# Scaling attention outputs by the inverse row sums per token group in the shared stage, not per pair of heads

## What was changed

The products of attention are stored to `OTd` as they are, sums included (`store_heads`). For each group of 512 tokens, `load_sums` reads one row of sums per head from `OTd` (128 partitions x 64), VectorE inverts them (`invert_sums`), `store_sums` writes them to DRAM, and `load_o` reads them back broadcast over 16 rows per head into `osum` beside the outputs; VectorE multiplies (`scale_o`) before `o_columns`. Groups 0 and 1 have their sums loaded and inverted during the expert blocks, the others two groups ahead. The scaling of group 0 stands between its second and third hidden unit, that of a later group at the end of the group before. GpSimd's share of `heads`, its tiles and its constant are removed.

```diff
...
@@ -197,8 +197,6 @@
             if b < NBLK - 1:
                 self.slot_columns(b + 1)
             self.block_up(b, 1)
-            if b == 0:
-                self.heads(NPAIR - 1, 1)
             if b:
                 self.block_down(b - 1)
             if b == NBLK - 1:
@@ -208,8 +206,11 @@
                 self.gather_weights(b + 3)
             if b + 4 < NBLK:
                 self.load_slots(b + 4)
-            if b < 2:
-                self.heads(NPAIR - 1, b + 2)
+            if b in (10, 20):
+                self.load_sums(b // 10 - 1)
+            elif b in (13, 23):
+                self.invert_sums(b // 10 - 1)
+                self.store_sums(b // 10 - 1)
             if b == NBLK - 2:
                 self.load_rows(0)
                 self.load_rows(1)
@@ -229,6 +230,8 @@
                 self.shared_down(g - 1)
             if g < NG:
                 self.shared_up(g, 1)
+                if g == 0:
+                    self.scale_o(0)
                 self.o_columns(g)
                 self.shared_up(g, 2)
             if 1 <= g < NG:
@@ -238,12 +241,18 @@
             if g < NG:
                 if g + 1 < NG:
                     self.load_o(g + 1)
+                if g + 2 < NG:
+                    self.load_sums(g + 2)
                 self.shared_up(g, 3)
                 if g + 1 < NG:
                     self.group_columns(g + 1)
                 self.shared_up(g, 4)
                 self.shared_up(g, 5)
+                if g + 1 < NG:
+                    self.scale_o(g + 1)
                 if g + 2 < NG:
+                    self.invert_sums(g + 2)
+                    self.store_sums(g + 2)
                     self.load_rows(g + 2)
         self.end()
@@ -283,8 +292,6 @@
                 if r + 1 < NPAIR:
                     self.place_rows(r + 1)
                 self.load_operands(r, 3)
-            if kc >= 4 and r >= 1:
-                self.heads(r - 1, kc // 2 - 1)
         if r % 2 == 0 and r // 2 < NE and kc == 1:
             self.pack_expert(r // 2)
         if s % 2 and s // 2 < NBLK:
@@ -305,11 +312,9 @@
 
     def next_pair(self, r):
         if r >= 1:
-            self.heads(r - 1, 0)
+            self.store_heads(r - 1)
         self.load_operands(r, 0)
         self.load_operands(r, 1)
-        if r >= 2:
-            self.heads(r - 2, 3)
 
     def load_operands(self, r, i):
...
@@ -429,7 +438,7 @@
         Xs = dram("Xs", [NSLOT, D])
         Ys = dram("Ys", [NSLOT, D])
         OTd = dram("OTd", [NPAIR, P, GT])
-        Sd = dram("Sd", [2, 4 * GT])
+        Sd = dram("Sd", [2, 16 * GT])
         Md = dram("Md", [2, 32 * P])
 
         x_v = t["x"].rearrange("b s d -> (b s) d").rearrange("(g p j) d -> g p j d", p=P, j=4)
@@ -488,10 +497,7 @@
         WRb = [sbuf(B, f"WR{i}", [P, RAW]) for i in range(3)]
         WB0 = sbuf(B, "WB0", [P, 2 * RAW], F32R)
         accs = sbuf(B, "accs", [P, 2, GT])
-        asum = sbuf(B, "asum", [P, GT])
-        sq = sbuf(B, "sq", [P, HD])
-        mone = sbuf(B, "mone", [P, HD])
-        sbuf(B, "spare", [P, 2 * S - 3 * GT - 2 * HD])
+        sbuf(B, "spare", [P, 2 * S - 2 * GT])
         ptb = sbuf(B, "ptb", [P, NPT // 2, S])
         zero = sbuf(B, "zero", [P, D])
         rt = {n: sbuf(B, "r_" + n, [P, NT, NE]) for n in ("eq", "o1", "o2", "t", "pa", "pb")}
@@ -509,7 +515,9 @@
 
         C = ExitStack()
         OH, OL = (sbuf(C, n, [P, 2, GT], F32R) for n in ("OH", "OL"))
-        sbuf(C, "sparec", [P, 2048])
+        osum = sbuf(C, "osum", [P, 2, GT])
+        osm = sbuf(C, "osm", [P, GT // 8])
+        sbuf(C, "sparec", [P, 2048 - 2 * GT - GT // 8])
         WR = [sbuf(C, f"WR{i}c", [P, RAW]) for i in range(3)]
         WB = [sbuf(C, "WB0c", [P, 2 * RAW], F32R)]
         gath = sbuf(C, "gath", [P, 4, 2, D])
@@ -950,7 +958,7 @@
 
             def o_columns(self, g):
                 self.w.wait_ge("sdn", 4 * g)
-                self.w.wait_ge("oro", 32 * (g + 1))
+                self.w.wait_ge("odv", g + 1)
                 self.e.copy(OH[:, :, :], orow[:, :, :]).then_inc(sem["och"], 1)
 
             def shared_up(self, g, j):
@@ -1193,6 +1201,15 @@
                 self.e.tensor_tensor(CL[:, b % 2, :, :], ps[:, 0:2, :], CH[:, b % 2, :, :].bitcast(F32),
                                      ALU.subtract).then_inc(sem["scl"], 1)
 
+            def invert_sums(self, g):
+                self.w.wait_ge("osl", 32 * (g + 1))
+                self.e.reciprocal(osm[:, :], osm[:, :]).then_inc(sem["orc"], 1)
+
+            def scale_o(self, g):
+                self.w.wait_ge("oro", 32 * (g + 1))
+                self.w.wait_ge("osb", 32 * (g + 1))
+                self.e.tensor_tensor(orow[:, :, :], orow[:, :, :], osum[:, :, :], ALU.mult).then_inc(sem["odv"], 1)
+
             def o_columns(self, g):
                 self.w.wait_ge("sdn", 4 * g)
                 self.w.wait_ge("och", g + 1)
@@ -1302,7 +1319,6 @@
                 e.dma_start(tri[:, :], t["c_tri"]).then_inc(sem["c_r"], 16)
                 e.dma_start(crow[:, :], t["c_row"]).then_inc(sem["c_r"], 16)
                 e.memset(onesm[:, :], 1.0).then_inc(sem["ones"], 1)
-                e.memset(mone[:, :], -1.0).then_inc(sem["ones"], 1)
                 e.memset(zero[:, :], 0.0).then_inc(sem["zmem"], 1)
 
             def max_unit(self, n, bank=None):
@@ -1318,17 +1334,6 @@
                     self.w.wait_ge("mnh", r + 1)
                     e.tensor_tensor(mneg[:, k2, :, 1, :], m16[:, k2, :, :], mneg[:, k2, :, 0, :], ALU.subtract
                                     ).then_inc(sem["mnl"], 1)
-
-            def heads(self, r, i):
-                if i == 1:
-                    self.w.wait_ge("ones", 2)
-                    self.w.wait_ge("asd", 16 * (r + 1))
-                    self.e.tensor_tensor(sq[:, :], sq[:, :], mone[:, :], ALU.pow).then_inc(sem["rcp"], 1)
-                if i != 3:
-                    return
-                self.w.wait_ge("asb", 16 * (r + 1))
-                self.e.tensor_tensor(accs[:, r % 2, :], accs[:, r % 2, :], asum[:, :], ALU.mult
-                                     ).then_inc(sem["nrm"], 1)
 
             def pack_expert(self, x):
                 e = self.e
@@ -1582,27 +1587,9 @@
                                      Md[r % 2, 16 * P * hh:16 * P * (hh + 1)].rearrange("(l n) -> l n", l=2)
                                      ).then_inc(sem[f"mx{r % 2}"], 16)
 
-            def heads(self, r, i):
-
-
-                e = self.e
-                k = r % 2
-                if i == 0:
-                    self.w.wait_ge("sdw", 16 * r)
-                    self.w.wait_ge("acc1", r + 1)
-                    e.dma_start(sq[:, :], accs[HD:P:32, k, :]).then_inc(sem["asd"], 16)
-                elif i == 1:
-                    self.w.wait_ge("asb", 16 * (r - 1))
-                    self.w.wait_ge("rcp", r + 1)
-                    e.dma_start(Sd[k].rearrange("(p n) -> p n", p=P), sq[:, :]).then_inc(sem["sdw"], 16)
-                elif i == 2:
-                    self.w.wait_ge("nrm", r)
-                    self.w.wait_ge("sdw", 16 * (r + 1))
-                    e.dma_start(asum[:, :], Sd[k].rearrange("(q u n) -> q u n", q=4, u=1).broadcast_to([4, 32, GT])
-                                ).then_inc(sem["asb"], 16)
-                else:
-                    self.w.wait_ge("nrm", r + 1)
-                    e.dma_start(OTd[r], accs[:, k, :]).then_inc(sem[f"ox{k}"], 16)
+            def store_heads(self, r):
+                self.w.wait_ge("acc1", r + 1)
+                self.e.dma_start(OTd[r], accs[:, r % 2, :]).then_inc(sem[f"ox{r % 2}"], 16)
 
             def load_slots(self, b):
                 self.w.wait_ge("zero", 16 * NBLK)
@@ -1627,6 +1614,23 @@
                 self.w.wait_ge("ocl", g)
                 for c in range(2):
                     self.e.dma_start(orow[:, c, :], otd_v[g // 2, c, g % 2, :, 0:HD, :]).then_inc(sem["oro"], 16)
+                self.w.wait_ge("osw", 16 * (g + 1))
+                self.w.wait_ge("odv", g)
+                for c in range(2):
+                    self.e.dma_start(osum[:, c, :], Sd[g % 2].rearrange("(c q u n) -> c q u n", c=2, q=8, u=1)[c]
+                                     .broadcast_to([8, 16, GT])).then_inc(sem["osb"], 16)
+
+            def load_sums(self, g):
+                attention_over(self.w)
+                self.w.wait_ge("osw", 16 * g)
+                for c in range(2):
+                    self.e.dma_start(osm[64 * c:64 * c + 64, :], otd_v[g // 2, c, g % 2, :, HD, :]
+                                     .rearrange("h (q n) -> h q n", q=8)).then_inc(sem["osl"], 16)
+
+            def store_sums(self, g):
+                self.w.wait_ge("osb", 32 * (g - 1))
+                self.w.wait_ge("orc", g + 1)
+                self.e.dma_start(Sd[g % 2].rearrange("(p n) -> p n", p=P), osm[:, :]).then_inc(sem["osw"], 16)
 
             def load_res(self, g):
                 self.w.wait_ge("acc1", NPAIR)
```

(12 more changed lines are left out.)

## The program it belongs to

```python
xn = _layernorm(x)
# attention
Q, K, V = ((xn @ W + b).reshape(B, S, H, Hd) for W, b in ((Wq, bq), (Wk, bk), (Wv, bv)))
scores = einsum('bqhd,bkhd->bhqk', Q, K) * Hd**-0.5 + slopes[h] * (k - q)
attn = softmax(scores, axis=-1)
a = einsum('bhqk,bkhd->bqhd', attn, V).reshape(B, S, D) @ Wo + bo
# experts and shared expert
router = xf @ Wg; top_logits, idx = top_k(router, 2); w = softmax(top_logits) at idx
h = silu(einsum('tc,ech->eth', xf, W1)) * einsum('tc,ech->eth', xf, W2)
y = einsum('eth,ehc,te->tc', h, W3, w) + (silu(xf @ Ws1) * (xf @ Ws2)) @ Ws3
return x + a + y
```

## The kernel as it stood

| what | value |
|---|---|
| time, median of 3 runs | 2360.09 us (2354.2 to 2362.65) |
| span of the profiled execution | 2353.9 us |
| PE busy | 2316.8 us (98%) |
| DVE busy | 1978.7 us (84%) |
| ACT busy | 1709.7 us (73%) |
| POOL busy | 1012.1 us (43%) |
| idle before DVE's maximum reductions, whole span | 6.8 us for PE |
| one shared group, 2091 to 2118 us: PE / DVE / ACT / POOL busy | 27.00 / 15.19 / 8.89 / 12.90 us |
| one stretch of attention, 600 to 700 us: PE / DVE / ACT / POOL busy | 100.00 / 99.83 / 91.46 / 26.38 us |

### One profiled run, no edit

The page is one execution under the profiler, slowest core; times in us unless marked ns, Lnnn a source line. Parts: engine busy times, 40 slices in busy tenths (PEclk is TensorE's granted clock), DMA queues, the critical chain, the costliest instruction groups (busy, mean ns, idle before and its releaser), DMA issues.

```text
span 2353.9 us, 50539 instructions
## 1 busy us (share of the span) xinstructions
PE 2316.8 (98%) x19358; PEld 1543.2 (66%) x19358; DVE 1978.7 (84%) x2874; ACT 1709.7 (73%) x3276; POOL 1012.1 (43%) x1013
## 2 busy tenths in 40 slices
PE   7999999999999999999999999999999999999998
PEld 6875444444444444444444438999999989888998
DVE  7888999999999999999999966777777765555555
ACT  4447888888999999998999997777777753333332
POOL 2112556553225555454454334434343354455444
PEclk9999999999999999999999999999999999999999
DMA  8994544543224444343343335777777753344432
GB/s 295 375 338 173 169 155 161 165 145 99 81 83 131 125 123 136 114 128 118 121 127 109 108 96 192 241 240 236 242 236 247 233 174 108 108 129 125 123 108 90
DMA packets 189745, 383.07 MB, mean 163 GB/s; under 512 B 54164, under 2 KB 100756, under 8 KB 176292
## 3 DMA queue, kind: packets, MB, share of 16 engines
q1 hardware_dynamic: 151536, 219.17, 29.1%
q0 software_dynamic: 36880, 159.87, 21.3%
q10 hardware_dynamic: 1088, 0.79, 0.1%
HBM read 247.86 MB, written 140.31 MB: 165 GB/s over the span
## 4 chain that ended last, share of the span: by engine, by line
PE 65%; DVE 29%; issue 3%; ACT 2%; DMA 1%; SPq 0%; POOL 0%; DVEq 0%; POOLq 0%; ACTq 0%
PE ps L569 62%; DVE mx L1054 17%; DVE mx L1051 10%; PE ps L582 3%; DMA Md<-mT 1%; ACT ptb L889 0%; ACT pta L889 0%; ACT qkH L869 0%; DMA xr<-Xn 0%; DMA OPS<-Md 0%; DVE mT L1070 0%; SPq L1562 0%; DMA xt<-in_x 0%; DVE qkL L1041 0%; POOL rstd L1270 0%
## 5 line engine op out<-in xcount | busy, mean ns | idle before, releaser
L569 PE MATMUL ps<-OPS 54*128 54x512 f32 (+1 forms) x4096 | 734.7, 439 | 5.2 <-DMA OPS<-Md 2.4
L1054 DVE TENSOR_REDUCE mx<-ps 128x2 f32<-128x1024 f32 x620 | 734.2, 1216 | 5.7 <-PE ps L569 4.8
L569 PEld LDWEIGHTS ps<-OPS 54*128 54x128 f32 (+1 forms) x4096 | 366.3, 184 | 394.0 <-ACT pta L889 263.7
L889 ACT ACTIVATE pta<-ps 128x512 f32<-128x512 f32 x1024 | 549.7, 605 | 65.5 <-PE ps L569 56.8
L889 ACT ACTIVATE ptb<-ps 128x512 f32<-128x512 f32 x1024 | 544.9, 609 | 47.4 <-PE ps L569 38.8
L1051 DVE TENSOR_REDUCE mx<-ps 128x1 f32<-128x512 f32 x808 | 514.0, 677 | 2.1 <-PE ps L569 2.0
L569 PE MATMUL ps<-OPS,WB 128*128 128x256 f32 (+2 forms) x2364 | 384.5, 315 | 3.1 <-DVE VB L1181 1.5
L569 PEld LDWEIGHTS ps<-OPS,WB 128*128 128x128 f32 (+1 forms) x2364 | 332.3, 183 | 28.2 <-issue 3.9
L569 PE MATMUL ps<-pta,VB 128*32 128x192 f32 (+7 forms) x4520 | 324.7, 370 | 0.0
L569 PE MATMUL ps<-ptb,VB 128*32 128x512 f32 (+1 forms) x3064 | 296.9, 461 | 0.0
L1314 POOL TENSOR_SCALAR m<-m 128x16 f32<-128x16 f32 x64 | 16.9, 265 | 540.8 <-DVE m L1064 540.8
(11 more groups left out here) (172 smaller groups left out, 2867.5 us busy)
## 6 DMA issues: line engine op xcount, KB each, us to landing
OPS<-QKh SPq DMA_DIRECT2D x512, 64.0 KB
Xs<-zero POOLq DMA_DIRECT2D x71, 256.0 KB, 3.6
xr<-Xs SPq DMA_DIRECT2D x71, 256.0 KB, 5.3
Ys<-VB SPq DMA_DIRECT2D x71, 256.0 KB, 5.0
QKh<-qkH SPq DMA_DIRECT2D x16, 1024.0 KB, 7.3
QKl<-qkL SPq DMA_DIRECT2D x16, 1024.0 KB, 8.8
OPS<-QKl SPq DMA_DIRECT2D x256, 64.0 KB
asum<-Sd SPq DMA_DIRECT2D x64, 256.0 KB
```

What stands on the lines that cost most here:

```text
L569: return self.e.matmul(o, l, r, start=start, stop=stop)
L889: self.e.activation(pt(m)[:, half * GT:(half + 1) * GT], ps[:, score_bank(n), :], ACT.Exp).then_inc(sem["exp"], 1)
L1054: self.e.reduce_max(mx[:, r % 2, hh, i, :], ps[:, bank - 1:bank + 1, :], AX.X).then_inc(sem["mxred"], 2)
```

## Forecast, written ahead of the run

In attention the prediction watched VectorE, kept busy nearly without a gap by maximum reductions. From 2360.1 us it took 2.1 at the expert entry and added 2.1 in shared group 0, other terms 0: 2360 us, range 2354 to 2367.

## Measured

New time over old: 0.9971, so close to no change.

The changed kernel takes 2353.07 us (median of 10 runs, 2351.43 to 2355.39) against 2360.14 us (10 runs, 2354.2 to 2365.26): ratio 0.9971, 95% interval 0.9962 to 0.998. It is about 7 us faster. The runs before spread over 11 us, those after over 4 us.

The account below looks back on a forecast made before the run.

Parts of the forecast that it names:

- the entry wait: Entry to the expert blocks: TensorE's 2.12 us wait behind GpSimd's wait for broadcast sums vanishes, -2.1 us.
- Attention: about 0 us: 64 pairs of heads: the work removed is not on VectorE's path and shortens no maximum reduction, about 0 us.
- Shared stage, group 0: +2.1 us: Group 0's scaling is on the path: 1.23 us plus about 0.9 us of lost overlap, +2.1 us.
- Later groups: 0 us: 15 later shared-stage groups: scaling and short reciprocal absorbed in VectorE's 3.77 us idle stretch, 0 us.
- The strongest case for a slower kernel: Sums late or slack short, TensorE waits some 1.2 us in 16 groups: 2379 us; slower by over 0.3% given 0.09.

## Looking back

### Why the prediction was wrong

The forecast was 2360 us (2354 to 2367) and no change; measured were 2353.07 us and a ratio of 0.9971 (0.9962 to 0.998). The steps one by one:

**The step that failed: the size of the entry wait.** The forecast gave the entry to the expert blocks 2.1 us: before, GpSimd stood there waiting for the broadcast sums of the last pair of heads, with the split of a weight block queued behind, and TensorE waited for that split. The wait was rightly named and is the main cause of the measured gain, but it is worth about 7 us. With only that multiplication and the store behind it moved two blocks later in the old kernel, the time was 2353.22 us against 2360.17 us. With only the last pair's chain (power, multiplication, three transfers) put back into the changed kernel, the time was 2360.81 us against 2359.45 us for the old kernel. So taking the wait away gives the gain, and bringing it back takes the gain away.

**What the 7 us consist of.** The forecast priced the idle time of TensorE alone. The clock belongs to it. The table cuts the profiles at the same products: the entry to the expert blocks from the last 18 products ahead of the wait to the next 18 behind it, the entry to the shared stage from the last hidden unit's products to the output projection (us).

| kernel | entry to the expert blocks | TensorE's wait in it | granted clock behind it | entry to the shared stage |
|---|---|---|---|---|
| old | 9.25 | 2.12 | 1.00 | 14.84 |
| old, multiplications and stores moved behind the row maxima | 14.29 | 5.26 | 0.50 for a time | 14.81 |
| old, last pair's multiplication two blocks later | 6.85 | none | 1.00 | 14.83 |
| changed | 6.87 | none | 1.00 | 16.84 |
| changed, last pair's old chain put back | 10.92 | 2.27 | 0.50 for a time | 16.82 |

Against 6.87 us the wait costs 2.4 us in the first row, 7.4 us in the second and 4.1 us in the last. Of the 7.4 us, 5.26 are idle time and 2.0 of the other 2.2 are products that ran for the most part at half clock (1.2 GHz) behind it: 5.30 us up to the next weight block, against 3.30 us in the changed kernel. The second row is from a run of 2360.75 us, near the median of its kernel and of the old one; the last is from the quickest run of its kernel, 2357.77 us, 3.0 us below the median. The clock of the timed runs points the same way: beside the experiments the old kernel was timed 43 times, and 33 of these runs had a mean granted clock of 0.996 or 0.997, as had all 11 with the last pair's chain put back, while 10 of 12 with the multiplication moved two blocks later had 0.998 or 0.999.

**Why it read as 2.1 us.** The forecast took the term from one execution and set it against the median of others. The profiled execution had a span of 2353.9 us; with the 1.8 us by which a run's time exceeded its span in the changed kernel, that is about 2355.7 us, while the median was 2360.09 us. The table of the profile held both numbers, and the 4 us between them should have raised the question where a usual execution spends them. That profile had the shortest wait of the three, no fall of the clock behind it, and a mean granted clock of 0.999, which one of the 43 later runs reached. That a usual execution loses 7.4 us here is seen in one profile only; the two undoing experiments agree with it.

**What is left of the sum.** The changed kernel also pays 2.0 us at the entry to the shared stage, so 7.4 us less there and 2.0 us more here give 5.4 us of the 7.1 measured. The other 1.7 us are inside the interval of about 2 us to either side and are not assigned: the first 160 us, which the change does not touch, were 1.3 us shorter in the profile after, and so they were in the old kernel with the multiplication moved (162.11 us to the first fold of the maxima, against 163.51 us before and 162.23 us after).

**What makes the wait long and uneven.** The 256 KB broadcast of the last pair was issued at 1431.5 us in the old kernel, beside two weight gathers from GpSimd. The queues in 1428 to 1440 us of that profile (packets, MB, share of the 16 engines):

```profile
q0 software_dynamic: 270, 2.14, 52.1%
q1 hardware_dynamic: 939, 0.92, 25.0%
```

From issue to the multiplication 7.2 us passed there (1431.50 to 1438.75), 7.6 us in the changed kernel with the chain put back (1429.68 to 1437.28), and 10.7 us in the profile with the 5.26 us wait (1431.32 to 1442.04). The Trainium skill's page "DMA: Bandwidth & Descriptors", section "Queues, rings and completion order", says that each DMA engine takes turns, packet by packet, between the queue rows that have work; both queues were busy in the stretch above, which fits, but no run here changed the gathers: that they lengthen the broadcast is argued and not shown.

**The spread is not all of it the wait.** The old kernel's runs lay between 2354.2 and 2365.26 us, the changed one's between 2351.43 and 2355.39 us. But kernels without the wait had long runs too: with the multiplication moved two blocks later, 2 of 12 took 2359.5 and 2359.7 us, and with the old transfers in the changed kernel, 1 of 10 took 2359.63 us. What made these long is open.

**Attention: about 0 us, borne out within 2 to 3 us.** The forecast said that taking GpSimd's power and multiplication and two transfers per pair out makes nothing faster. (It counted one transfer too few: sums to a tile, tile to DRAM and the broadcast back all go.) The 1,024-column reductions took 1215 ns in the median against 1214 before. With the old transfers of the sums put back in the changed kernel the time was 2353.7 us, 0.6 us above it, inside the interval. The profiles agree: between the first and the last fold of the maxima lie 1223.6 to 1225.3 us in the three forms of the old kernel, all chains in place, and 1223.5 to 1224.7 us in the changed kernel and its four variants. By time alone a small gain stays possible: with the last pair's chain back the ratio was 1.0006 (0.9997 to 1.0015), and since that kernel also pays the 2.0 us of the shared stage, up to about 2.7 us from the other 63 pairs would fit (an estimate: 2.0 us and the 0.7 us below 1). A second cause that I looked for after the result fell too: moving the multiplication and the output store behind the row maxima more than halved the queue's wait for them, 91.2 us to 42.5 us, and the ratio was 0.9996 (0.9988 to 1.0005).

**Shared stage, group 0: +2.1 us, right in the trace, and sometimes more.** The scaling took 1.22 us where 1.23 was forecast, and TensorE's wait for OL grew from 0.93 to 2.95 us, by 2.0 us. An xr transfer that came 0.7 us sooner, ahead of this entry, gave part of it back, so the two profiles differ by 1.3 us from the expert blocks to the shared groups. The clock that the forecast left out acts here too. In the changed kernel with its store put later and in the one with the old transfers added, the granted clock fell to half behind waits of 2.94 and 3.18 us, and the entry took 17.97 and 18.25 us, 3.1 and 3.4 us more than the 14.84 us before. With the scaling cut to 8 of 512 columns TensorE's wait was 2.11 us, and the clock fell as well, so the entry took 17.16 us; by time that experiment decides nothing (0.9966, 0.9954 to 0.9978).

**Later groups: 0 us, the size right, the reason only in part.** The strongest case for a slower kernel had the sums land after VectorE reaches the scaling. They did, in 15 groups, 51.8 us of waiting of VectorE in sum. Yet TensorE was busy for all 26.91 us of a group, before and after, and from the output projection of group 0 to the end it took 417.4 us in both kernels. The forecast leaned on 3.77 us of idle time of VectorE; the longest wait, 4.9 us, with the scaling of 1.22 us behind it, is more than that and still cost nothing, so the slack was larger than forecast.

### What to carry to other kernels

Before a term of the sum is read from one trace, set that execution's own length against the median and the spread of the timed runs: where it is quick by more than the effect at stake, a wait that depends on a transfer may be more than twice as long in a usual run, and the range has to say so. Price a wait of TensorE with what follows it: read the granted clock behind the wait, and measure from products ahead of it to products behind it, not the idle time alone (5.26 us idle was 7.4 us lost). Where an engine that works in order must wait for a transfer, look at what stands behind the wait: one multiplication of 1.3 us, listed two expert blocks later, was worth as much as the whole change. And a large sum of waiting (91 us of a queue, 52 us of VectorE) says nothing until it is seen that TensorE's idle time answers to it.

### What the runs showed of the hardware

GpSimd's power of 128x16 elements took 2.9 to 3.5 us before, and VectorE's reciprocal of 128x64 elements, four times as many, 0.54 us in the changed kernel. A 256 KB broadcast from 8 KB in DRAM took 7.2 and 10.7 us from issue to use in two executions of the same instructions at this place. After 5.26 us without a product TensorE's granted clock stood at 0.50, and the next products took 5.30 us instead of 3.30; after 2.12 us it stayed at 1.00 in one profile, after 2.27 us it fell in another. VectorE's split of 128x704 elements from SBUF took 2.06 us with GpSimd's multiplication of 128x512 beside it (at 1443.75 us in the old kernel with that multiplication moved) and 0.87 us ahead of it (at 1436.88 us), while the 1,024-column reductions out of PSUM lasted 1207 to 1226 ns in the old kernel throughout.
